# Seven products of quarters in place of eight for the adjacency blocks left of the diagonal

### What is the reference?

```python
h = relu(layernorm(x))
x = x + adj @ (h * (u >= 0.1) / 0.9)          # layer 1
h = relu(layernorm(x))
x = x + (adj @ (h @ W) + b)                   # layer 2
```

### Which lines change?

Most "both" items of rows 4 to 15 become "seven" items. The block is seen as 2 x 2 quarters of 256 source nodes by 256 result nodes, and the two layers' features as a matrix of two columns; VectorE forms four sums of quarters (one in place), GpSimd four sums of features, and TensorE does seven products, 14 matmuls of 256 columns. Two products go straight into the row's layer-1 sum, five gather in two PSUM banks over the whole row and are added out at its end by seven VectorE instructions. The load of such a block is put two items earlier, its quarters are made up to three items ahead, the slots go from 16 to 15, and the bank used for layer 1's turned rows and the final products is given up to the new sums. The windows of the queues in `merged` are changed with it.

```diff
-SLOTS = 16
+SLOTS = 15
+SEVEN_FROM = 4
+SEVEN_LOAD, SEVEN_MADE, SEVEN_SETS = 2, 3, 2
+SUM_BANKS, SEVEN_BANKS = 4, 2
-PARTS = [(0, 1), (1, 4), (4, PAIRS)]
+PARTS = [(0, PAIRS // 2), (PAIRS // 2, PAIRS)]
+A11_B11, S2_T2, S1_T1, S4_B22, S3_T3 = (0, 0, 0), (0, 0, 1), (1, 0, 0), (0, 1, 0), (0, 1, 1)
+TERMS = [(1, BOTH_NODES, A11_B11, True), (1, 1, S2_T2, True), (1, 1, S3_T3, True),
+         (2, BOTH_NODES, A11_B11, True), (2, BOTH_NODES, S1_T1, True), (2, BOTH_NODES, S2_T2, True),
+         (2, BOTH_NODES, S4_B22, False)]
...
     def both(self, s, k):
-        return Item("both", [self.operand(s, k)], k, s, s + 1)
+        whole = s < SEVEN_FROM or (s, k) == (BLOCKS - 1, BLOCKS - 2)
+        return Item("both" if whole else "seven", [self.operand(s, k)], k, s, s + 1)
...
-                items += merged([both, ones, again, late], ROW_LEAD)
+                items += merged([both, ones, again, late], [SEVEN_OFF, (0, 0), (0, 0), LATE_OFF])
...
+    sevens = [t for t in items if t.kind == "seven"]
+    loads.sort(key=lambda load: load.first - (SEVEN_LOAD if items[load.first].kind == "seven" else 0))
...
+    for n, t in enumerate(sevens):
+        t.nth, t.set = n, n % SEVEN_SETS
+        t.at = max(t.n - SEVEN_MADE, t.loads()[0].released, sevens[n - SEVEN_SETS].n if n >= SEVEN_SETS else 0)
...
+            def make_quarters(t):
+                a11, a12, a21, a22 = (quarter(t, nodes, tiles) for nodes in range(2) for tiles in range(2))
+                s1, s2, s4 = (quarters[:, t.set, n, :, :] for n in range(3))
+                dve.wait_ge(block_arrived[t.loads()[0].slot], t.loads()[0].arrived)
+                if t.nth >= SEVEN_SETS:
+                    dve.wait_ge(used, sevens[t.nth - SEVEN_SETS].n + 1)
+                nc.vector.tensor_tensor(s1, a21, a22, ALU.add).then_inc(seven_made, 1)
+                nc.vector.tensor_tensor(a21, a11, a21, ALU.subtract).then_inc(seven_made, 1)
+                dve.wait_ge(seven_made, 4 * t.nth + 1)
+                nc.vector.tensor_tensor(s2, s1, a11, ALU.subtract).then_inc(seven_made, 1)
+                dve.wait_ge(seven_made, 4 * t.nth + 3)
+                nc.vector.tensor_tensor(s4, a12, s2, ALU.subtract).then_inc(seven_made, 1)
...
             for n in range(END - 1):
                 if n in closing:
-                    add_sum(closing[n])
+                    (add_sum if closing[n].seven is None else add_seven)(closing[n])
+                for t in sevens:
+                    if t.at == n:
+                        make_quarters(t)
...
+            def seven(t):
+                a11, a12, s3, a22 = (quarter(t, nodes, tiles) for nodes in range(2) for tiles in range(2))
+                s1, s2, s4 = (quarters[:, t.set, n, :, :] for n in range(3))
+                b11, b12, b21, b22 = (features_of(t, tiles, layer) for tiles in range(2) for layer in (1, 2))
+                t1, t2, t3, t4 = (mixed[:, t.set, n, :, :] for n in range(4))
...
+                pe.wait_ge(seven_mixed, 4 * t.nth + 4)
+                for j in range(2):
+                    product(A11_B11, a11, b11, j, first=True)
+                    of_layer_1(1, 1, a22, t4, j)
+                for j in range(2):
+                    of_layer_1(j, 0, a12, b21, j)
+                pe.wait_ge(seven_made, 4 * t.nth + 2)
+                for j in range(2):
+                    product(S1_T1, s1, t1, j, first=True)
+                    product(S3_T3, s3, t3, j, first=True)
+                pe.wait_ge(seven_made, 4 * t.nth + 4)
+                for j in range(2):
+                    product(S2_T2, s2, t2, j)
+                    done = product(S4_B22, s4, b22, j)
+                return done
```

More of the change, by code:

```diff
@@ L67, in __init__ @@
         self.kind, self.operands, self.k, self.row, self.unit, self.tiles = kind, operands, k, row, unit, tiles
-        self.steps = 2 if kind == "one" else len(tiles)
+        self.steps = 2 if kind == "one" else 3.5 if kind == "seven" else len(tiles)
         self.needs = k + 2 if tiles.stop == TILES or k else 1
@@ L80, in __init__, with merged @@
     def __init__(self, p, half, n):
-        self.p, self.half, self.first, self.ahead = p, half, n, None
+        self.p, self.half, self.first, self.ahead, self.seven = p, half, n, None, None
 def stays(i, k):
     return k <= i // 2 * 2 + 1 + KEPT
-def merged(queues, lead):
+def merged(queues, windows):
     total = sum(t.steps * STEP for q in queues for t in q)
@@ L96, in merged @@
                 continue
[L97 to L101, removed]
+            begin, end = windows[n][0], max(total - windows[n][1], windows[n][0] + 1.0)
+            if now < begin and any(d < len(r) and now >= w[0] for d, r, w in zip(done, queues, windows)):
+                continue
+            at = begin + (end - begin) * (done[n] + 0.5) / len(q)
             if best is None or at < best[0]:
@@ L149, in layer_2_of @@
             late[-1].k1 = other.k
+        if 0 < k < BLOCKS - 1:
+            late.append(self.both(k + 1, k))
         for p in range(PAIRS - 1, -1, -1):
@@ L156, in layer_2_of @@
                     self.waiting.append((min(k + 2, BLOCKS), Item("pair", again, k)))
-        if 0 < k < BLOCKS - 1:
-            late.append(self.both(k + 1, k))
         return late
@@ L245, in plan @@
             load.until = n
+    sevens = [t for t in items if t.kind == "seven"]
+    loads.sort(key=lambda load: load.first - (SEVEN_LOAD if items[load.first].kind == "seven" else 0))
     free, holder, count = [-1] * SLOTS, [None] * SLOTS, [0] * SLOTS
-    for load in loads:
+    for n, load in enumerate(loads):
         load.slot = min(range(SLOTS), key=lambda q: free[q])
-        assert free[load.slot] < load.first, "a block needs a slot that is still held"
+        assert free[load.slot] < min(later.first for later in loads[n:]), "a block needs a slot that is still held"
         count[load.slot] += 1
@@ L253, in plan @@
         holder[load.slot], free[load.slot] = load, load.until
+    released = -1
+    for load in loads:
+        released = max(released, load.before.until if load.before else -1)
+        load.released = released
+    for n, t in enumerate(sevens):
+        t.nth, t.set = n, n % SEVEN_SETS
+        t.at = max(t.n - SEVEN_MADE, t.loads()[0].released, sevens[n - SEVEN_SETS].n if n >= SEVEN_SETS else 0)
+        assert t.at < t.n
     unit_items = {m: [[], []] for m in range(UNITS)}
@@ L259, in plan @@
             for half in range(2):
-                if t.kind == "one" or (t.kind == "both" and half != t.row % 2) or (t.kind == "mix" and half == 1):
+                if t.kind in ("one", "seven") or (t.kind == "both" and half != t.row % 2) \
+                        or (t.kind == "mix" and half == 1):
                     unit_items[t.unit][half].append(n)
-    unit_first = {m: [h[0] for h in halves] for m, halves in unit_items.items()}
-    unit_last = {m: [h[-1] for h in halves] for m, halves in unit_items.items()}
+    unit_first = {m: {half: h[0] for half, h in enumerate(halves) if h} for m, halves in unit_items.items()}
+    unit_last = {m: {half: h[-1] for half, h in enumerate(halves) if h} for m, halves in unit_items.items()}
+    unit_end = {max(t.n for t in items if t.unit == m): m for m in range(UNITS)}
     sums, row_sum = [], {}
@@ L276, in plan @@
             sums.append(t.sum)
[L277 to L281, removed]
+        elif t.kind in ("both", "seven"):
+            if (t.row, t.kind) not in row_sum:
+                row_sum[t.row, t.kind] = Sum(t.row // 2, t.row % 2, n)
+                row_sum[t.row, t.kind].seven = t.row if t.kind == "seven" else None
+                sums.append(row_sum[t.row, t.kind])
+            t.sum = row_sum[t.row, t.kind]
         if t.sum is not None:
             t.sum.last = n
-    done, ahead_done, opened = 0, {}, set()
+    done, ahead_done, opened, seven_done = 0, {}, set(), {}
     for q in sorted(sums, key=lambda q: q.last):
@@ L292, in plan @@
         opened |= halves
-        done += 1 if q.ahead is None else 2
+        done += len(TERMS) if q.seven is not None else 1 if q.ahead is None else 2
         q.done = done
+        if q.seven is not None:
+            assert not q.opens
+            seven_done[q.seven] = done
         if q.ahead is not None:
             ahead_done[q.ahead] = done
-    bank_free, bank_of = [-1] * SUM_BANKS, [None] * SUM_BANKS
+    bank_free, bank_of = [-1] * (SUM_BANKS + SEVEN_BANKS), [None] * (SUM_BANKS + SEVEN_BANKS)
+    q_before = None
     for q in sums:
-        q.bank = min(range(SUM_BANKS), key=lambda b: bank_free[b])
+        if q.seven is not None:
+            q.before = q_before or max((r for r in bank_of[SUM_BANKS:] if r), key=lambda r: r.done)
+            q_before = q
+            continue
+        q.bank = min(range(SUM_BANKS if q.last >= sevens[0].n else len(bank_free)), key=lambda b: bank_free[b])
         assert bank_free[q.bank] < q.first, "more open sums than banks"
@@ L302, in plan @@
         bank_free[q.bank], bank_of[q.bank] = q.last, q
```

(92 more changed lines are left out.)

28 lines of the change are left out of this document (17 added, 11 removed).

### What does the profiler show before the change?

The page is one execution under the profiler, slowest core; times in us unless marked ns, Lnnn a source line. Parts: engine busy times, 40 slices in busy tenths (PEclk is TensorE's granted clock), DMA queues, the critical chain, the costliest instruction groups (busy, mean ns, idle before and its releaser), DMA issues.

```text
span 918.3 us, 10443 instructions
## 1 busy us (share of the span) xinstructions
PE 900.0 (98%) x4488; PEld 415.4 (45%) x4488; DVE 234.5 (26%) x449; ACT 42.8 (5%) x120; POOL 2.6 (0%) x13
## 2 busy tenths in 40 slices
PE   6799999999999999999999999999999999999998
PEld 5445444444444444444444444444444444444443
DVE  5364732323203202030303021030220300300334
ACT  3100000000000000000000000000000000000000
POOL 1000000000000000000000000000000000000000
PEclk9999999999999999999999999999999999999999
DMA  8999999999999999999999999989999999999993
GB/s 348 421 420 420 422 420 422 420 421 421 421 420 421 420 421 420 421 419 421 403 419 379 410 367 380 399 339 369 385 353 382 371 386 419 390 390 389 412 422 149
DMA packets 52909, 363.53 MB, mean 396 GB/s; under 512 B 5728, under 2 KB 6016, under 8 KB 10752
## 3 DMA queue, kind: packets, MB, share of 16 engines
q1 hardware_dynamic: 52800, 362.83, 97.5%
q0 software_dynamic: 64, 0.03, 0.0%
HBM read 360.74 MB, written 2.10 MB: 395 GB/s over the span
## 4 chain that ended last, share of the span: by engine, by line
PE 92%; DMA 5%; SPq 2%; issue 0%; DVE 0%
PE banks L720 45%; PE row_sums L695 37%; PE banks L714 6%; DMA blocks<-in_adj 5%; PE banks L730 3%; SPq L464 1%; PE row_sums L704 1%; PE banks L807 0%; PE finished L772 0%; PE row_sums L772 0%; SPq L447 0%; SPq L446 0%; DVE x L654 0%
## 5 line engine op out<-in xcount | busy, mean ns | idle before, releaser
L720 PE MATMUL banks<-blocks,features 128*64 128x512 f32 x1912 | 665.2, 593 | 0.0
L695 PE MATMUL row_sums<-blocks,features 128*64 128x512 f32 x1696 | 547.1, 592 | 1.5 <-DMA blocks<-in_adj 1.5
L720 PEld LDWEIGHTS banks<-blocks,features 128*64 128x64 f32 x1912 | 221.3, 137 | 215.6 <-issue 215.1
L695 PEld LDWEIGHTS row_sums<-blocks,features 128*64 128x64 f32 x1696 | 192.7, 137 | 201.6 <-issue 196.4
L617 DVE TENSOR_TENSOR acc<-acc,banks 64x512 f32<-64x512 f32 (+1 forms) x112 | 76.8, 686 | 597.9 <-PE banks L720 540.7
L714 PE MATMUL banks<-blocks,features 128*64 128x512 f32 x224 | 98.1, 592 | 0.1
L524 ACT ACTIVATE turned<-finished 32x128 f32<-32x128 f32 (+1 forms) x68 | 17.8, 262 | 790.3 <-DVE finished L584 789.1
L730 PE MATMUL banks<-blocks,features 128*64 128x256 f32 x240 | 54.3, 379 | 0.1
L714 PEld LDWEIGHTS banks<-blocks,features 128*64 128x64 f32 x224 | 30.6, 137 | 29.0 <-issue 28.8
L730 PEld LDWEIGHTS banks<-blocks,features 128*64 128x64 f32 x240 | 32.8, 137 | 21.7 <-issue 8.5
L704 PE MATMUL row_sums<-blocks,features 128*64 128x256 f32 x256 | 30.5, 382 | 7.1 <-DMA blocks<-in_adj 7.1
(11 more groups left out here) (48 smaller groups left out, 97.0 us busy)
## 6 DMA issues: line engine op xcount, KB each, us to landing
blocks<-in_adj SPq DMA_DIRECT2D x339, 1024.0 KB, 13.0
out<-x SPq DMA_DIRECT2D x7, 256.0 KB, 3.6
x<-in_x SPq DMA_DIRECT2D x1, 1024.0 KB, 10.9
acc<-in_u SPq DMA_DIRECT2D x1, 1024.0 KB, 12.9
blocks<-in_adj SPq DMA_DIRECT2D x2, 512.0 KB, 25.1
x<-in_x SPq DMA_DIRECT2D x1, 768.0 KB, 7.2
acc<-in_u SPq DMA_DIRECT2D x1, 768.0 KB, 8.8
x<-in_x SPq DMA_DIRECT2D x1, 256.0 KB, 3.1
```

Source lines behind the costliest of these rows:

```text
L695: return nc.tensor.matmul(row_sums[at, t.unit % 2, nodes], features[:, tile_of(k, j), 0:D], tile, start=first and t.n == unit_first[t.unit ...
L720: return nc.tensor.matmul(banks[at, t.sum.bank, nodes], features[:, tile_of(t.k, j), D:2 * D], tile, start=t.n == t.sum.first and j == t.t ...
```

### How long did it take before?

| what | before |
|---|---|
| median of three runs | 919.41 us |
| profiled execution: its time, its span | 920.12 us, 918.3 us |
| PE busy, matmul records | 900.0 us (98%), 4488 |
| DVE busy, ACT busy, POOL busy | 234.5 us (26%), 42.8 us (5%), 2.6 us |
| granted TensorE clock | 1.0 (2.4 GHz) in every slice |
| DMA: bytes moved, mean rate | 363.53 MB, 396 GB/s |
| a load of a block, issue to landing (median) | 13.0 us |
| the load queue's waits for a slot, released by matmuls | 573.7 + 129.1 + 13.1 us |

### What did the forecast say?

TensorE and near-saturated DMA were taken to bound the kernel together: 38 us less matmul work gives 881 us, but the DMA's floor near 890 us plus 8 us of stalls gives 898 us, range 885 to 915 us.

### Faster or slower?

The edit hardly moved the run time (-0.27%).

The changed kernel took 918.13 us (median of 20 runs, 912.53 to 921.4) against 919.62 us before: a ratio of 0.9973, 95% interval 0.996 to 0.9986. That is faster, by 0.3%, where 2.3% was forecast.

A forecast was written before the change was run, and what follows sets the result against it.

The forecast's parts named there:

- Matmul work: TensorE's blocks: seven products take 2.99 us in place of 3.42, 0.43 us less; 89 blocks give 38 us less, 881 us.
- The stalls: TensorE where quarters come late: 8 us expected on top of the DMA's floor near 890 us.
- VectorE's additions: Four of 128x512 per block, about 0.7 us each, 250 us in all; VectorE has room unless its order makes TensorE wait.
- The floor of the loads: DMA: 363.53 MB at 420 GB/s need 866 us; with losses at start and end, a floor near 890 us.
- The way to slower: With 15 slots, queued transfers shrink; quarters wait on late blocks, TensorE loses 0.6 us at 89 blocks: 935 us; slower 0.17.

### Why the forecast of 898 us was wrong, and why the change gained only 0.3%

The forecast took 38 us of matmul work off (881 us if nothing else bounds), put a floor of 890 us under it for the loads, and added 8 us of stalls where quarters come late. That allows 17 us over 881; the kernel took 918.1 us, 37 over it.

- **Matmul work: right.** A block of seven products takes 3.02 us, a whole one 3.43; over 89 blocks the work went from 874.7 to 836.4 us.
- **The stalls: wrong, and this is the step that failed.** The 8 us were given to TensorE waiting for VectorE's sums of quarters, and the trace has no such wait on TensorE's matmuls. Two other losses stood there: waits for GpSimd and for late blocks. The time that the items took beyond their matmul work rose by 39.0 us, from 16.7 to 55.7, and ate the 38.3 us whole.
- **GpSimd was put at nothing.** The forecast costed VectorE's additions only. GpSimd's four additions of 128x128 take 0.46 us each alone and 0.90 beside VectorE's, which go from 0.69 to 0.94; together they make a block ready every 3.57 us in a run of such blocks, where TensorE needs 3.0. That cost TensorE 15.0 us. With GpSimd's sums left out the kernel took 902.0 us, 16 us less. On this pair of engines the Trainium skill, "SBUF — State Buffer", section "SBUF: two separate sides", says that they share one pair of ports, which a VectorE operation with two inputs in SBUF and a GpSimd operation that reads SBUF hold exclusively. The traces agree that each slows the other; but side by side one addition of each takes 0.87 us from start to start, less than the 0.69 + 0.46 = 1.15 us of one wholly behind the other, so in these traces neither waits for the whole of the other.
- **Late blocks: the other half.** They cost 16.6 us after the first twelve items (before 2.5), and stretches at 1.2 GHz behind such gaps some 6 us more. Keeping blocks of seven off a row's ends bunches repeated pairs, 5 us of loads for 3.4 us of matmuls, at its start, while one slot less is there to bridge them. With whole blocks in that order late blocks cost 15.7 us with 15 slots and 6.7 with 16; with 15 slots and the old, more even order 4.7. So neither does it alone, and with seven products and the even order (GpSimd's sums and most of the emptying of the banks left out) 10.9 stayed. All these kernels also load the blocks that the change makes into seven products two items early, and at the changed kernel's three longest waits behind the first twelve items such a load landed just ahead of the block that TensorE waited for; no run took that back.
- **The floor of the loads: open.** No run came down to 890 us: the lowest, with GpSimd's sums out of the way, an even order and six of the seven additions that empty the two banks left out, took 900.9. What 16 slots or later loads would do for the seven products was not tried.
- **The way to slower** was named as fewer queued transfers (13.0 us to landing became 10.4), but through quarters that wait on a late block, 0.6 us each at 89 blocks. VectorE did wait 29.0 us for blocks, without TensorE waiting on it; TensorE's own waits were for the pairs and single blocks at row starts.
- **That it came out faster at all was luck.** The forecast gave faster by over 0.2% a chance of 0.78, and it was faster by 0.3%. But in the profiled executions a lead of 2.0 us was there before the first block of seven, from the kernel's start, which the forecast doesn't treat; at the last pair 1.6 us of it were left.

The main cause of the outcome, then: the 38.3 us that the seven products save were given back, 15 to 16 us to GpSimd's additions that run beside VectorE's and slower than TensorE's products, and about 20 us to blocks that come late, most of them at row starts, with the lower clock behind them. The windows that bunch the load-heavy items and the slot that is gone make most of the late blocks where blocks are multiplied whole. The windows can't simply be removed: without them TensorE lost 32.6 us at seven row changes to the emptying of the two banks, and the kernel took 949.6 us. How the 20 us would split between order, slots and early loads with the seven products stays open.

### What carries over to other kernels?

Cost every engine that a change gives work to, per item and beside its neighbours' work, and compare that with the main engine's time in a run of such items, not with the engine's share of the span: here GpSimd was busy 28% of the span and still set the pace in runs of such blocks. Where two resources are near their limit together, as TensorE and the loads were here, a saving on one shows only if the order keeps both fed; moving items about to hide one wait (here the hand-over of banks) can starve the other queue, most of all when the same change takes a buffer. And look where in the span a small gain arises before you credit the change with it.

### What did the runs show of the hardware?

Matmuls of 256 columns ran at the full rate, 28 records in 3.02 us with a new weight load for each. VectorE's 128x512 additions on SBUF and GpSimd's 128x128 ones, given side by side, alternate at 0.87 us a pair, and both come out longer than alone (0.94 for 0.69, 0.90 for 0.46). After gaps of 2 to 5 us on TensorE the granted clock often fell to 1.2 GHz for a while: in the changed kernel near 255, 662 and 730 us, and behind six of the seven hand-overs of the kernel with the old windows. It costs about half the pace there: sixteen records that take 3.43 us elsewhere took 6.18 us in the stretch with a mean granted clock of 0.59.
